# First maxima ahead of the last tile's transposes, back keys masked by ScalarE, group 3's keys by GpSimd

### What is the reference?

```python
x = x + 0.5 * ffn(layernorm(x))
x = x + attn(layernorm(x))
x = x + 0.5 * ffn(layernorm(x))

def attn(x):                              # S = 512, D = 128, 16 heads of 8
    h = rms_norm(x, norm1_w)
    q, k, v = split_heads(h @ wq.T), split_heads(h @ wk.T), split_heads(h @ wv.T)
    q, k = rope(q), rope(k)
    scores = einsum("bhqd,bhkd->bhqk", q, k) / sqrt(8)
    scores = where(causal, scores, -inf)
    ctx = einsum("bhqk,bhkd->bhqd", softmax(scores), v)
    y = x + merge_heads(ctx) @ wo.T
    h2 = rms_norm(y, norm2_w)
    return y + (silu(h2 @ w1.T) * (h2 @ w3.T)) @ w2.T
```

### Which lines change?

TensorE transposes tile 3's columns after the first two units of maxima instead of before all of them. VectorE masks heads 1 to 3 of group 0's front and nothing of its back; ScalarE masks head 0 of the front, and of the back it copies the queries first and then all four heads, signalling each head, so that a unit of maxima waits for its own heads alone. The transposes that fed VectorE's back bank are gone. Group 3's keys are copied once by ScalarE into a new buffer `k3`, from which GpSimd makes the four masked versions. Two of the units of maxima that stood between `mT` and the first score unit are placed behind score units 2 and 4, and one clock-keeping matmul is dropped.

```diff
--- before.py
+++ after.py
@@ -524,7 +524,7 @@
 UNITS = score_units()
 NU = len(UNITS)
 
-KEEP_CLOCK = {"start": 16, "xT f": 2, "hT 0": 2, "qkv 3": 5, "columns 2": 3,
+KEEP_CLOCK = {"start": 16, "xT f": 2, "hT 0": 2, "qkv 3": 5, "columns 2": 2,
               "cT 0": 1, "wo 0": 2, "wo": 1, "xT ia": 4, "xT a": 4}
 XT_AFTER = 1
 Y_AFTER = 2
@@ -539,7 +539,7 @@
 
     uses = [(("hT", 0), "act_hT", 0), (("hT", 1), "act_hT", 1)]
     uses += [(("qkv", i), "act", bank) for i, bank in enumerate((2, 3, 4, 2))]
-    uses += [(("dve k", 0), "dve", 3), (("act kq", 0), "act", 5), (("dve k", 1), "dve", 4), (("act kq", 1), "act", 6)]
+    uses += [(("dve k", 0), "dve", 3), (("act kq", 0), "act", 5), (("act kq", 1), "act", 6)]
     uses += [(("kT", 1), "act", 1), (("qT", 1), "act", 0)]
     uses += [(("kT", 2), "act", 5), (("qT", 2), "act", 6), (("kT", 3), "act_k3", 1)]
     uses += [(("mT", 0), "act", 0), (("qT", 3), "act", 0), (("mT", 1), "act", 0)]
@@ -595,7 +595,7 @@
         qk = sb("qk", [P, NT, 2, D], F32)
         cos_part, sin_part = sb("cos_part", [P, 2, 2 * D], F32), sb("sin_part", [P, 2, 2 * D], F32)
         hn, x_mean = sb("hn", [P, NT, D], F32), sb("x_mean", [P, NT], F32)
-        hT = sb("hT", [P, S], F32)
+        hT, k3 = sb("hT", [P, S], F32), sb("k3", [P, S], F32)
         neg_max = sb("neg_max", [P, 2, NT, HG], F32)
         ctxs = sb("ctxs", [P, 2, S], F32)
         recip = sb("recip", [P, 2, NT, HG], F32)
@@ -667,6 +667,7 @@
         scores, exps, masks = sem("scores"), sem("exps"), sem("masks")
         ctx_done, ctx_read, last_ctx_read = sem("ctx_done"), sem("ctx_read"), sem("last_ctx_read")
         recips, cT_hi = sem("recips"), sem("cT_hi")
+        back_k, k3_ready = sem("back_k_copied"), sem("k3_ready")
         x_done = sem("x_done")
         stored = sem("stored")
 
@@ -852,31 +853,29 @@
             unit_engine.tensor_tensor(k_cols[:, i, :, K_LO], heads_of(i, 1), k_cols[:, i, :, 0:DK].bitcast(F32),
                                       ALU.subtract).then_inc(done, 1)
 
-        def pe_first_columns(pe):
-
-            others = [(M.pe_take(pe, ("kT", 1)), kx), (M.pe_take(pe, ("qT", 1)), qx)]
-            for i in range(NT):
-                j, at = i // NTH, i % NTH * P
-                if at == 0:
-                    dve_bank, act_bank = M.pe_take(pe, ("dve k", j), SH), M.pe_take(pe, ("act kq", j))
-                if i == NTH:
-                    pe_keep_clock(pe, "columns 2")
-                if i < NT - 1:
-                    pe.wait_ge(qk_lo, i + 1)
-                else:
-                    pe.wait_ge(last_qk_lo, 1)
-                k, q = (t[:, i, 0:P].bitcast(F32) for t in (kx, qx))
-                dve_k = pe.transpose(dve_bank[:, at:at + P], k, ident[:, :])
+        def pe_first_columns(pe, i):
+
+            j, at = i // NTH, i % NTH * P
+            if i < NT - 1:
+                pe.wait_ge(qk_lo, i + 1)
+            else:
+                pe.wait_ge(last_qk_lo, 1)
+            k, q = (t[:, i, 0:P].bitcast(F32) for t in (kx, qx))
+            if j == 0:
+                bank = M.pe_take(pe, ("dve k", 0), SH)
+                dve_k = pe.transpose(bank[:, at:at + P], k, ident[:, :])
                 if at:
                     dve_k.then_inc(M.filled, 1)
-                pe.transpose(act_bank[:, at:at + P], k, ident[:, :])
-                act_kq = pe.transpose(act_bank[:, SH + at:SH + at + P], q, ident[:, :])
-                if at:
-                    act_kq.then_inc(M.filled, 1)
-                for bank, t in others:
-                    done = pe.transpose(bank[:, i * P:(i + 1) * P], t[:, i, P:2 * P].bitcast(F32), ident[:, :])
-                    if i == NT - 1:
-                        done.then_inc(M.filled, 1)
+            bank = M.pe_take(pe, ("act kq", j))
+            pe.transpose(bank[:, at:at + P], k, ident[:, :])
+            act_kq = pe.transpose(bank[:, SH + at:SH + at + P], q, ident[:, :])
+            if at:
+                act_kq.then_inc(M.filled, 1)
+            for name, t in (("kT", kx), ("qT", qx)):
+                bank = M.pe_take(pe, (name, 1))
+                done = pe.transpose(bank[:, i * P:(i + 1) * P], t[:, i, P:2 * P].bitcast(F32), ident[:, :])
+                if i == NT - 1:
+                    done.then_inc(M.filled, 1)
 
         def pe_columns(pe, names):
 
@@ -900,20 +899,39 @@
             if HG - 1 in heads:
                 last.then_inc(M.reader(("kT", c)), 1)
 
-        def act_first_kq(act, j):
-
-            M.wait_filled(act, ("act kq", j))
-            bank, cols = M.bank(("act kq", j)), slice(j * SH, (j + 1) * SH)
-            for r in (0, 1):
-                act.activation(kz[:, r, cols], bank[:, 0:SH], ACT.Copy, scale=rows[:, r:r + 1])
-            act.activation(qT[:, 0, cols], bank[:, SH:S], ACT.Copy).then_inc(M.read["act"], 1)
-
-        def dve_first_k(dve, j):
-            M.wait_filled(dve, ("dve k", j))
-            bank, cols = M.bank(("dve k", j), SH), slice(j * SH, (j + 1) * SH)
-            for r in (2, 3):
-                last = v.tensor_scalar(kz[:, r, cols], bank, rows[:, r:r + 1], None, ALU.mult)
+        def act_front_kq(act):
+
+            M.wait_filled(act, ("act kq", 0))
+            bank = M.bank(("act kq", 0))
+            act.activation(kz[:, 0, 0:SH], bank[:, 0:SH], ACT.Copy, scale=rows[:, 0:1])
+            act.activation(qT[:, 0, 0:SH], bank[:, SH:S], ACT.Copy).then_inc(M.read["act"], 1)
+
+        def act_back_kq(act):
+
+            M.wait_filled(act, ("act kq", 1))
+            bank = M.bank(("act kq", 1))
+            act.activation(qT[:, 0, SH:S], bank[:, SH:S], ACT.Copy)
+            for r in range(HG):
+                done = act.activation(kz[:, r, SH:S], bank[:, 0:SH], ACT.Copy, scale=rows[:, r:r + 1])
+                done.then_inc(back_k if r < HG - 1 else M.read["act"], 1)
+
+        def dve_front_k(dve):
+            M.wait_filled(dve, ("dve k", 0))
+            bank = M.bank(("dve k", 0), SH)
+            for r in (1, 2, 3):
+                last = v.tensor_scalar(kz[:, r, 0:SH], bank, rows[:, r:r + 1], None, ALU.mult)
             last.then_inc(M.read["dve"], 1)
+
+        def act_k3(act):
+
+            M.wait_filled(act, ("kT", 3))
+            act.activation(k3[:, :], M.bank(("kT", 3)), ACT.Copy).then_inc(M.reader(("kT", 3)), 1)
+
+        def pool_k3(pool):
+            M.wait_read(pool, ("kT", 3))
+            for r in range(HG):
+                last = g.tensor_scalar(kz[:, HG * 3 + r], k3[:, :], rows[:, r:r + 1], None, ALU.mult)
+            last.then_inc(k3_ready, 1)
 
         def pe_max(pe, c, unit):
 
@@ -1161,6 +1179,7 @@
                 X.wait_filled(pool, (0, max_units(0)[0]))
                 for name in POOL_LO:
                     pool_weights_lo(pool, name)
+                pool_k3(pool)
                 for c in range(NG):
                     pool_mask(pool, c)
                 for j in range(HALVES):
@@ -1194,14 +1213,13 @@
                 for i in range(NT):
                     act_values(act, i)
                     act_qk_hi(act, i)
-                for j in range(HALVES):
-                    act_first_kq(act, j)
+                act_front_kq(act)
+                act_back_kq(act)
                 for c in (1, 2):
                     act_k(act, c, range(HG))
                     act_q(act, "qT", c)
-                act_k(act, 3, range(HG - 1))
                 act_q(act, "mT", 0)
-                act_k(act, 3, [HG - 1])
+                act_k3(act)
                 for c in range(NG):
                     for u in range(NU):
                         if u == MT_BEFORE and c + 1 < NG - 1:
@@ -1293,10 +1311,9 @@
                     dve_rope_sum(dve, i - 1)
                     dve_rope_sin(dve, i)
                 dve_rope_sum(dve, NT - 1)
-                dve_first_k(dve, 0)
+                dve_front_k(dve)
                 dve.wait_ge(consts, 1)
                 qk_lo_parts(dve, v, NT - 1, last_qk_lo)
-                dve_first_k(dve, 1)
                 for c in range(NG):
                     for unit in max_units(c):
                         dve_max(dve, c, unit)
@@ -1396,18 +1413,25 @@
                 pe_keep_clock(pe, "qkv 3")
                 pe.wait_ge(consts, 1)
 
-                pe_first_columns(pe)
+                for i in range(NTH):
+                    pe_first_columns(pe, i)
+                pe_keep_clock(pe, "columns 2")
+                pe_first_columns(pe, NTH)
                 pe.wait_ge(masks16_ready, 1)
+                M.wait_read(pe, ("act kq", 0))
+                M.wait_read(pe, ("dve k", 0))
+                units = max_units(0)
+                pe_max(pe, 0, units[0])
                 M.wait_read(pe, ("qkv", 3))
+                pe_max(pe, 0, units[1])
+                pe_first_columns(pe, NT - 1)
+                pe_max(pe, 0, units[2])
                 later = {2: ("kT", 2), 4: ("qT", 2), 8: ("kT", 3)}
-                ready = 0
-                for n, unit in enumerate(max_units(0)):
-                    if n == 2:
```

(16 more changed lines are left out.)

### Where does the old version spend its time?

One profiled execution on the slowest core, in us unless ns is written; L12 is line 12 of the kernel. 1 busy time (PEld: TensorE's weight loads), 2 busy tenths in 40 slices (PEclk: granted clock), 3 DMA queues, 4 the chain that ended last, 5 costly groups with the idle time before them and its releaser, 6 DMA issues.

```text
span 140.2 us, 3222 instructions; the slowest of 8 cores (139.1 to 140.2 us)
## 1 busy us (share of the span) xinstructions
PE 129.1 (92%) x916; PEld 96.9 (69%) x916; DVE 85.6 (61%) x220; ACT 88.0 (63%) x197; POOL 35.6 (25%) x64
## 2 busy tenths in 40 slices
PE   4999879999988999999999999996899979999992
PEld 1358579999944775666467464543599658999991
DVE  1618886695388899899848835125575767452011
ACT  4026898842639899698738669851552268996420
POOL 6325750000446350015105125502200234100000
PEclk9999999999999999999999999999999999999999
DMA  3978103440200000000000000000000000000002
GB/s 102 181 266 240 39 5 98 92 150 5 75 0 2 0 7 0 0 0 0 7 0 0 0 0 5 0 2 5 0 0 0 5 0 7 0 9 2 5 0 75
DMA packets 2613, 4.85 MB, mean 35 GB/s; under 512 B 672, under 2 KB 1056, under 8 KB 2592
## 3 DMA queue, kind: packets, MB, share of 16 engines
q1 hardware_dynamic: 2448, 4.56, 11.5%
q10 hardware_dynamic: 144, 0.01, 0.1%
HBM read 4.30 MB, written 0.26 MB: 33 GB/s over the span
## 4 chain that ended last, share of the span: by engine, by line
PE 83%; issue 5%; DVE 5%; ACT 3%; POOL 1%; DVEq 0%; ACTq 0%; POOLq 0%
PE psum L413 23%; PE psum L964 9%; PE psum L924 9%; PE psum L447 8%; PE psum L732 6%; PE psum L998 6%; PE psum L301 4%; PE psum L310 4%; PE psum L926 3%; PE psum L887 3%; PE psum L801 2%; PE psum L250 1%; PE psum L1037 1%; PE psum L326 1%; ACT place L334 1%
## 5 line engine op out<-in xcount | busy, mean ns | idle before, releaser
L413 PE MATMUL psum<-wide,h 128*128 128x256 f32 x256 | 32.0, 284 | 1.5 <-DVE place L357 1.3
L413 PEld LDWEIGHTS psum<-wide,h 128*128 128x128 f32 x256 | 31.0, 188 | 2.3 <-issue 2.3
L933 DVE TENSOR_REDUCE neg_max<-psum 128x1 f32<-128x384 f32 (+3 forms) x44 | 25.7, 637 | 3.5 <-PE psum L926 3.0
L975 ACT ACTIVATE place<-psum 128x512 f32<-128x512 f32 x40 | 22.3, 602 | 8.3 <-PE psum L964 7.8
L924 PE MATMUL psum<-wide,qT 128*128 128x512 f32 (+1 forms) x44 | 18.3, 427 | 0.3
L964 PE MATMUL psum<-qT,wide 128*128 128x384 f32 (+2 forms) x64 | 17.6, 355 | 0.5 <-ACT place L975 0.2
L986 POOL TENSOR_SCALAR_AFFINE_SELECT place<-place 128x512 f32<-128x512 f32 x16 | 10.2, 651 | 30.1 <-ACT place L975 30.0
L732 PE MATMUL psum<-zero 128*128 128x512 bf16 x40 | 13.2, 468 | 2.0 <-DVE ones L1243 2.0
L437 ACT ACTIVATE hy<-psum,scales 128x256 f32<-128x256 f32 x16 | 7.6, 474 | 9.2 <-PE psum L413 8.9
L183 POOL TENSOR_TENSOR ln_factor<-ln_base,exponent 128x2 f32<-128x2 f32 x8 | 5.5, 693 | 30.4 <-DVE ln_base L163 30.1
L964 PEld LDWEIGHTS psum<-qT,wide 128*128 128x128 f32 x64 | 10.3, 192 | 3.5 <-issue 3.2
(11 more groups left out here) (136 smaller groups left out, 215.7 us busy)
## 6 DMA issues: line engine op xcount, KB each, us to landing
raw_h<-in_ffn_h SPq DMA_DIRECT2D x4, 512.0 KB, 4.9
raw_w<-in_ffn_w SPq DMA_DIRECT2D x2, 256.0 KB, 3.9
place<-in_attn_w SPq DMA_DIRECT2D x2, 256.0 KB, 3.4
x<-in_x SPq DMA_DIRECT2D x1, 256.0 KB, 2.9
w<-in_ffn_w SPq DMA_DIRECT2D x1, 256.0 KB, 2.9
wa<-in_attn_qkvo SPq DMA_DIRECT2D x1, 256.0 KB, 2.9
iw<-in_attn_w SPq DMA_DIRECT2D x1, 256.0 KB, 2.8
out_x<-x SPq DMA_DIRECT2D x2, 128.0 KB, 1.9
```

Source lines behind the costliest of these rows:

```text
L413: last = pe.matmul(bank, w[:, k, cols], self.b.H[:, j, src, k, dp], start=(k == 0 and dp == HI), stop=(k == KC - 1 and dp == LO))
L933: v.tensor_reduce(neg_max[:, c % 2, i, r0:r0 + n], seen, AX_X, ALU.max, negate=True).then_inc(X.read["dve"], 1)
L975: act.activation(PT[:, c % 2, u], psum[:, score_bank(n), :], ACT.Exp, scale=SCALE).then_inc(exps, 1)
```

### How fast was the old version?

| what | value |
|---|---|
| median of 3 runs | 141.66 us (141.43 to 141.68) |
| the profiled execution: its time | 141.78 us |
| its span on the slowest core | 140.2 us (cores 139.1 to 140.2) |
| granted TensorE clock | 1.000 (core 5: 0.999) |
| TensorE busy | 129.1 us, 92% |
| ScalarE busy | 88.0 us, 63% |
| VectorE busy | 85.6 us, 61% |
| GpSimd busy | 35.6 us, 25% |
| TensorE's share of the chain that ended last | 83% |

### Did it help?

Change in run time: +0.30%.

| | median us | range, runs | ratio to before (95%) |
|---|---|---|---|
| before | 141.62 | 141.12 to 141.74, 9 | |
| changed | 142.01 | 141.81 to 142.14, 9 | 1.0030 (1.0019 to 1.0041) |

A forecast was written before the change was run, and what follows sets the result against it. ScalarE's copies were to bound the scores' start; two maxima among the scores made the sixth 0.37 us late, about half absorbed by TensorE's idle time. That left +0.19 us on 141.66: 141.85 us, range 141.1 to 142.4.

The forecast's parts named there:

- VectorE starts earlier, and loses the lead: Group 0's maxima: VectorE starts about 0.7 us sooner, at 47.5 us, then pauses for qT 2 and kT 3.
- ScalarE's copies bound the start of the scores at 57.0 us: Before the scores: copies of groups 1 and 2 end at 56.35 us, mT 0's at 56.95; scores start 0.27 us sooner.
- The moved units put the sixth score 0.37 us late: TensorE's first scores: two more maxima between them cost 0.64 us, so the sixth comes at 61.16 us, 0.37 us late.
- GpSimd's four maskings lie long before their use: Group 3's keys: GpSimd's four maskings come long before they are needed; no cost was put in the sum.
- TensorE's idle time absorbs half of the delay: Behind the sixth score: TensorE's 0.34 us of idle time in five takes up about half of the 0.37 us delay.

The follow-up runs named there:

- group 3's part alone: Kernel before, with only group 3's keys copied once by ScalarE after the first mT and masked four times by GpSimd: 141.41 us against 141.60, ratio 0.9983.

### Why the prediction came close, and which of its steps were wrong

The forecast was 141.85 us (141.1 to 142.4), a loss of 0.19 us, with chances of 0.34 for a change within 0.2% and 0.35 for a larger loss; measured were 142.01 us, a loss of 0.39 us or 0.3%. The main cause of that outcome is a sum of three parts. VectorE lost its early start by pauses in group 0's reductions, mostly behind ScalarE's copies, which left group 1's first exponential 0.33 us late; GpSimd's masking of group 3's keys lengthened VectorE's cast of group 1's maxima from 0.18 to 0.51 us, another 0.33 us; and 0.27 us came back because ScalarE's stream, three recorded instructions shorter, no longer had an exponential at the place where it starts late. 0.33 + 0.33 - 0.27 is 0.39. The first two parts were each taken out by an edit of their own; the third was taken out of the kernel before. The forecast came to its loss by other terms: 0.37 us for the moved units, less about half of it for idle time of TensorE. That the time came out so near is in part luck, since the two parts that it had not foreseen, the cast's 0.33 us and the late start's 0.27 us, nearly cancel.

- **VectorE starts earlier, and loses the lead.** Forecast was a lead of 0.7 us that the waits for ScalarE's back copies use up. The lead was sized too large already on paper: a masking of 0.88 us taken away against a copy of 0.44 us added gives 0.44. The first reduction came 0.41 us sooner and group 0's last one ended 0.58 us later. With the queries of group 2 and the keys of group 3 transposed two units later each, group 0's last reduction ended 0.14 us later than in before and the last exponential came 0.36 us sooner. The mechanism was right for these 0.44 of the 0.99 us lost; another 0.28 us, ahead of the fourth reduction, stand behind ScalarE's first back key in the trace (copied at 49.06 us, and TensorE's load for the fourth unit began at 49.28), and no edit took them out. The size was wrong: the forecast took the lead away but let the reductions cost nothing beyond it.
- **ScalarE's copies bound the start of the scores at 57.0 us.** This step failed. ScalarE's copies of groups 1 and 2 were to end at 56.35 us. They ended at 55.75 us, and ScalarE then waited 0.75 us for the transposes of mT 0, which waited for VectorE's subtraction. VectorE's reductions bound the first score, at 57.24 us. The chain of waits names ScalarE here, since its copy of group 2's queries happened to end at 55.75 us, just when TensorE began to load mT 0's weights (start us, us, what; `qT` L892 is that copy):

```profile
52.95 2.31 ACT wide L898 x4
55.26 0.50 ACT qT L892
55.76 0.01 issue
55.77 0.64 PE psum L886 x4
```

  The delay from the end of VectorE's subtraction (55.52 us) to that load (55.74 us) is 0.22 us, and it was 0.23 us in before. And mT 0 goes into the bank that held group 1's queries, whose copy had ended at 52.95 us. Both tell VectorE from ScalarE.
- **The moved units put the sixth score 0.37 us late.** It came at 61.22 us, 0.43 us late, where 61.16 was forecast (0.50 us late when each core's times are counted from a common instruction). The size is right, though the scores started 0.24 us later than said and the stretch from the first to the sixth took 3.98 us instead of 4.16. As a judgement on the moved units it was too harsh: with them put back alone the kernel lost as much within the intervals (141.98 us against 141.67, ratio 1.0022, 1.0008 to 1.0037), and its first score came 0.53 us later.
- **GpSimd's four maskings lie long before their use.** True, but this step failed in what it left out. They were done 7.7 us before group 3's first unit, but they ran beside VectorE. With them cut to 16 of 512 columns the cast was back at 0.18 us and the kernel took 141.78 instead of 142.01 us. This term of 0.33 us was missing from the sum.
- **TensorE's idle time absorbs half of the delay.** This step failed. What came back, 0.27 us, was not idle time of TensorE. In before, ScalarE started the third exponential of group 1 0.32 us after its wait was over, at its 187th recorded instruction (counted from 0) on all 8 cores. One idle instruction added to the kernel before removed that and gave 141.32 us against 141.59, ratio 0.9980 (0.9971 to 0.9989). In the changed kernel a wait stands at that place, and nothing is lost.

With both costs taken out of the changed kernel (the two sets of transposes later, the maskings 16 columns wide), it took 141.41 us; its last exponential ended 0.29 us ahead of before's, the same as for the kernel before with one idle instruction more (0.30 us; 141.32 us). Against a kernel before without its gap, the early maxima, the new sharing of copies and the moved units together thus win nothing, even when their two costs are gone.

One limit remains. The shifts inside the kernel are read from one execution of each, as the median of 8 cores. The measured times stand up to 0.2 us above them (with the two sets of columns later: +0.20 us measured, +0.04 at the last exponential), so the split of the loss is known to 0.1 us at best.

### What carries over to other kernels?

Before work is moved to an engine that has room, look at what runs beside it, not only at when its result is needed: a small operation on a critical hand-over can be lengthened by it. When copies from PSUM are put later, list who takes each of their banks next in the producer's order. And before a difference of 0.2% is put down to a schedule, compare the starts of the same instructions along both traces and look for a start that comes late after a wait that was already over: one instruction more or less moved this kernel by as much as its schedule did.

### What did the runs show of the hardware that was not expected?

A GpSimd operation delays VectorE only in a part of its own time. GpSimd's masking of 128x512 took 1.57 us. On core 0 of the changed kernel the cast began 0.22 us after such an operation and ended 0.73 us after its start; the subtraction, begun 0.84 us after it and still beside it, took its usual 0.19 us. With group 3's part alone, the subtraction began 0.27 us after one and ended 0.76 us after its start; the cast of that kernel, begun just ahead of the operation, kept its 0.19 us. In the kernel with the moved units put back, on one core, the cast began 0.01 us after one and ended 0.72 us after its start. Reductions of 128x512 from PSUM beside all of them kept their 0.68 to 0.69 us. The Trainium skill, page "SBUF — State Buffer", section "Who interferes with whom", says that casts in a two-port mode, and VectorE instructions with two SBUF inputs, contend with GpSimd, and that reductions don't on this chip. The traces agree for the subtraction and the reductions; they agree for the cast if it runs in such a mode, which no trace tells. It also says that the loser is blocked for the whole of the other instruction; here the measurement decides otherwise, since VectorE got through 0.8 us before the GpSimd operation ended.

VectorE and ScalarE each start late at fixed places of their instruction streams, whatever work is there. Counted in recorded instructions from 0, waits included, and the same on all 8 cores, VectorE started its 187th 0.42 us after the wait ahead of it began in all nine kernels in which a reduction stood there, and its 315th and 443rd in the one kernel in which they were additions (usual: 0.07 us); ScalarE did so at its 187th and 315th in two kernels, 0.34 us after the wait began (usual: 0.06). Where a wait instruction fell on the place, no late start is seen. In the kernel before, a load of 8 KB on an instruction queue began 0.65 to 0.80 us after ScalarE's 187th instruction on the eight cores, and 0.66 to 0.70 us after it with group 3's part alone. The Trainium skill, page "Runtime: NRT & Kernel Launch", section "Instruction fetch mechanics", says that engines refill their instructions in blocks of 256 and that crossing a boundary is mostly hidden. The traces agree as far as most places cost nothing, but on the critical path one cost 0.27 us, and the places lie 128 recorded instructions apart. That the boundary of a block is the cause is not shown; shown is that the places keep their numbers when instructions are added or taken away.
